# Eight-core DLRM tower: the spread of x0 in five pieces, late weights queued behind chunk 1's rows, and a new order around chunk 1's transposes

## The diff under test

The spread of x0 is loaded in five pieces of two pairs instead of three (2, 3 and 5 pairs), still with one DMA a quadrant, so 20 DMAs a chunk instead of 12. The SP queue issues layer 2's whole weights and four small loads only when chunk 1's gathers have landed. GpSimd's subtraction for layer 2's low weights moves behind chunk 1's `right_rows`. In chunk 0's layer 1 pair 3 (whole) moves from fourth to ninth place, and pair 6 comes in among the first six. The left transposes of chunk 1 still follow pair 2, the right ones still pair 4, which is now the fourth pair. The gathers are counted in four groups; ScalarE repeats the first two ahead of pair 2's `high`, and the other two behind it. The low sums of the first six pairs come four items later, not two, so between the pairs of layer 0. The outputs of layer 0 are taken behind pair 8, six at a time.

```diff
-PIECES = ((0, 2), (2, 5), (5, 10))
-GROUPS = ((0, 2), (2, 9), (9, 10))
+PIECES = ((0, 2), (2, 4), (4, 6), (6, 8), (8, 10))
+GROUPS = ((0, 2), (2, 7), (7, 9), (9, 10))
 LOW_BEHIND = 2
+FIRST_LOW_BEHIND = 4
...
-    (0, "L1"): ((0, None), (1, None), (2, "pool"), (3, None), (4, "pool"), (5, "pool"),
-                (6, "pool"), (7, "tile"), (8, "pool"), (9, "pool")),
+    (0, "L1"): ((0, None), (1, None), (2, "pool"), (4, "pool"), (5, "pool"), (6, "pool"),
+                (7, "tile"), (8, "pool"), (3, None), (9, "pool")),
...
+def low_behind(n):
+    return FIRST_LOW_BEHIND if n < CUT else LOW_BEHIND
 def sums_in_order():
     out = []
     for n, x in enumerate(ITEMS):
         out.append((x, "main"))
-        if n >= LOW_BEHIND and way(ITEMS[n - LOW_BEHIND]):
-            out.append((ITEMS[n - LOW_BEHIND], "low"))
-    return out + [(x, "low") for x in ITEMS[-LOW_BEHIND:] if way(x)]
+        out += [(ITEMS[m], "low") for m in range(n + 1) if m + low_behind(m) == n and way(ITEMS[m])]
+    return out + [(x, "low") for m, x in enumerate(ITEMS) if m + low_behind(m) >= len(ITEMS) and way(x)]
...
-LEFT_ROWS_AFTER = (0, "L1", 1)
+LEFT_ROWS_AFTER = {(0, "L1", 1): range(0, 2), (0, "L1", 2): range(2, len(GROUPS))}
 LEFT_AFTER = (0, "L1", 2)
 RIGHT_AFTER = (0, "L1", 4)
-OUTPUTS_AFTER = {(0, "L1", 7): ((1, "L0"), (0, 1, 2)), (0, "L1", 8): ((1, "L0"), (3, 4, 5)),
-                 (0, "L1", 9): ((1, "L0"), (6,))}
+OUTPUTS_AFTER = {(0, "L1", 8): ((1, "L0"), (0, 1, 2, 3, 4, 5)), (0, "L1", 9): ((1, "L0"), (6,))}
...
             for p in range(len(PIECES)):
                 load_spread(0, p)
+            for n, (at, end) in enumerate(GROUPS):
+                sp.wait_ge(gathered[1][n], 16 * (end - at))
             sp.dma_start(w_sb["L2"][:, :, :], w2).then_inc(whole_in, 16)
...
-            pool.wait_ge(high_w_ready, 2)
-            pool.tensor_tensor(low_w["L2"]..., to_split["L2"], high_w["L2"]..., ALU.subtract)
+            pool.wait_ge(blank_ready, 3)
             for n, (at, end) in enumerate(GROUPS):
                 pool.wait_ge(gathered[1][n], 16 * (end - at))
             pool.tensor_copy(gat[:, 1, GAT:2 * GAT, :], gat[:, 1, 0:GAT, :]).then_inc(twice_ready, 1)
             ...
             pool.tensor_copy(shifted("right"), shifts_of(1)).then_inc(right_rows_ready, 1)
+            pool.wait_ge(high_w_ready, 2)
+            pool.tensor_tensor(low_w["L2"]..., to_split["L2"], high_w["L2"]..., ALU.subtract)
...
-                if item == LEFT_ROWS_AFTER:
+                if item in LEFT_ROWS_AFTER:
                     act.wait_ge(left_done[0], LEFT_COPIES)
-                    for n in range(len(GROUPS)):
+                    for n in LEFT_ROWS_AFTER[item]:
                         repeat_left(1, n)
...
-                for p, (at, _) in enumerate(PIECES):
-                    if item == (0, "L1", at):
-                        dve.wait_ge(spread_in[0][p], 16 * FPT)
+                if item[:2] == (0, "L1"):
+                    dve.wait_ge(spread_in[0][g // 2], 16 * FPT)
```

More of the change, by code:

```diff
@@ L381, in _ @@
                 gather(1, j)
-            pool.wait_ge(high_w_ready, 2)
-            pool.tensor_tensor(low_w["L2"][:, :, :].rearrange("p t s -> p (t s)"), to_split["L2"],
-                               high_w["L2"][:, :, :].rearrange("p t s -> p (t s)").bitcast(F32),
-                               ALU.subtract).then_inc(low_w_ready, 1)
+            pool.wait_ge(blank_ready, 3)
             for n, (at, end) in enumerate(GROUPS):
@@ L395, in _ @@
             pool.tensor_copy(shifted("right"), shifts_of(1)).then_inc(right_rows_ready, 1)
+            pool.wait_ge(high_w_ready, 2)
+            pool.tensor_tensor(low_w["L2"][:, :, :].rearrange("p t s -> p (t s)"), to_split["L2"],
+                               high_w["L2"][:, :, :].rearrange("p t s -> p (t s)").bitcast(F32),
+                               ALU.subtract).then_inc(low_w_ready, 1)
             for item in ITEMS:
@@ L566, in product @@
                 if item == FIRST_OF[1, "L1"]:
-                    for p in range(len(PIECES)):
-                        dve.wait_ge(spread_in[1][p], 16 * FPT)
-                for p, (at, _) in enumerate(PIECES):
-                    if item == (0, "L1", at):
-                        dve.wait_ge(spread_in[0][p], 16 * FPT)
+                    for piece_in in spread_in[1]:
+                        dve.wait_ge(piece_in, 16 * FPT)
+                if item[:2] == (0, "L1"):
+                    dve.wait_ge(spread_in[0][g // 2], 16 * FPT)
                 if way(item) == "tile":
```

## What the kernel has to compute

```python
e = jnp.stack([tbl_f[ids[:, f]] for f in range(39)], axis=1)      # (512, 39, 16)
x0 = xk = e
for idx, (W, b) in enumerate([(w0, b0), (w1, b1), (w2, b2)]):      # W: (39, fields of xk, 128)
    z = relu(jnp.einsum('bhd,bkd,hks->bsd', x0, xk, W) + b[None, :, None])
    if idx != 2:
        xk, rest = z[:, :64, :], z[:, 64:, :]
        direct.append(rest)
    else:
        direct.append(z)
logit = jnp.sum(jnp.concatenate(direct, axis=1), axis=-1)          # (512, 256)
h = relu(jnp.concatenate([logit, dense_ctx], axis=1) @ W_top1 + b_top1)
h = relu(h @ W_top2 + b_top2)
y = h @ W_top3
```

## Where the time went without the edit

| | |
|---|---|
| time, median of 3 (lowest to highest) | 128.69 us (128.64 to 129.08) |
| the profiled execution: own time, span of its slowest core | 128.81 us, 126.6 us |
| spans of all cores | 122.2 to 126.6 us |
| busy, share of the span: PE / DVE / POOL / ACT | 79% / 63% / 62% / 50% |
| PE by the windows view: 36.3 to 43.5 us | 0.00 us busy |
| PE by the windows view: 43.5 to 62.7 us | 19.14 of 19.2 us busy |
| PE by the windows view: 62.7 to 70.7 us | 5.18 of 8.0 us busy |
| PE by the windows view: 70.7 to 86 us | 15.29 of 15.3 us busy |

### Its profile

How to read it: one execution, slowest core, us unless ns; L and a number is a source line. 1 busy time by engine, 2 the same in 40 slices (tenths; PEclk the granted TensorE clock), 3 DMA queues, 4 the chain that set the end, 5 groups by cost and what they waited for, 6 DMA issues and landing times.

```text
span 126.6 us, 1094 instructions; the slowest of 8 cores (122.2 to 126.6 us)
## 1 busy us (share of the span) xinstructions
PE 100.6 (79%) x374; PEld 67.4 (53%) x374; DVE 79.5 (63%) x83; ACT 63.1 (50%) x82; POOL 78.0 (62%) x49
## 2 busy tenths in 40 slices
PE   0039759994840299999955999999999999999992
PEld 0014159982210285955533677666676876766660
DVE  1000094995790025199955898999989899993301
ACT  4001544768500707100899969886998936330200
POOL 1878770578891941930538997789768999910000
PEclk9999977999999559999999999999999999999959
DMA  2797048269997001399997000000000000000000
GB/s 33 248 303 206 6 80 258 29 136 226 254 204 178 6 5 26 51 203 232 220 203 254 3 0 0 5 0 0 0 0 0 0 0 0 0 5 0 0 0 0
DMA packets 4053, 10.67 MB, mean 84 GB/s; under 512 B 1226, under 2 KB 2219, under 8 KB 3644
## 3 DMA queue, kind: packets, MB, share of 16 engines
q1 hardware_dynamic: 3408, 10.45, 33.6%
q0 software_dynamic: 640, 0.16, 1.8%
HBM read 10.44 MB, written 0.16 MB: 84 GB/s over the span
## 4 chain that ended last, share of the span: by engine, by line
PE 60%; POOL 12%; DMA 10%; ACT 9%; issue 6%; DVE 1%; DVEq 0%
PE psum L699 20%; PE psum L689 18%; POOL gat L358 12%; PE psum L707 10%; DMA gat<-table_dram,index 9%; PE psum L662 5%; PE psum L669 3%; ACT high L425 3%; ACT left_rows L410 2%; PE psum L781 2%; ACT psum L462 2%; PE psum L712 2%; DMA ids_sb<-ids_dram 1%; DVE logit L599 1%; ACT left L452 1%
## 5 line engine op out<-in xcount | busy, mean ns | idle before, releaser
L366 POOL TENSOR_TENSOR low<-prod,high 128x1024 fp32r<-128x1024 f32 x21 | 50.0, 2399 | 17.8 <-ACT high L425 17.7
L582 DVE TENSOR_TENSOR prod<-spread,psum 128x1024 f32<-128x1024 f32 x31 | 36.7, 1214 | 2.9 <-ACT psum L462 2.9
L699 PE MATMUL psum<-high,high_w_L 128*128 128x512 f32 x58 | 24.9, 429 | 10.1 <-ACT high L425 10.1
L689 PE MATMUL psum<-prod,w_sb 128*128 128x512 f32 x60 | 28.5, 598 | 2.4 <-DVE prod L556 1.9
L425 ACT ACTIVATE high<-prod 128x1024 fp32r<-128x1024 f32 x21 | 21.9, 1054 | 12.2 <-DVE prod L582 11.8
L358 POOL DMA_INDIRECT gat<-table_dram,index x20 | 20.9, 1046 | 10.3 <-issue 5.5
L699 PE MATMUL psum<-high,low_w_L 128*128 128x512 f32 x58 | 23.3, 402 | 0.0
L707 PE MATMUL psum<-low,high_w_L 128*128 128x512 f32 x58 | 21.6, 453 | 0.0
L699 PEld LDWEIGHTS psum<-high,high_w_L 128*128 128x128 f32 x58 | 11.1, 192 | 16.2 <-issue 9.2
L689 PEld LDWEIGHTS psum<-prod,w_sb 128*128 128x128 f32 x60 | 10.9, 189 | 13.0 <-issue 9.8
L536 DVE TENSOR_TENSOR prod<-left,psum 128x512 f32<-128x512 f32 (+3 forms) x15 | 12.2, 860 | 5.2 <-PE psum L669 5.1
(11 more groups left out here) (46 smaller groups left out, 82.6 us busy)
## 6 DMA issues: line engine op xcount, KB each, us to landing
spread<-x_rows SPq DMA_DIRECT2D x8, 320.0 KB, 8.4
spread<-x_rows SPq DMA_DIRECT2D x8, 192.0 KB, 5.2
spread<-w_split_dram SPq DMA_DIRECT2D x1, 1024.0 KB, 5.9
spread<-x_rows SPq DMA_DIRECT2D x8, 128.0 KB, 3.6
spread<-w_split_dram SPq DMA_DIRECT2D x1, 896.0 KB
w_sb<-w_dram SPq DMA_DIRECT2D x2, 384.0 KB
w_sb<-w0a_dram SPq DMA_DIRECT2D x1, 512.0 KB, 5.0
spread<-w0b_dram SPq DMA_DIRECT2D x1, 512.0 KB, 6.3
```

Of the source, the lines that this page charges most:

```text
L366: pool.tensor_tensor(low[:, h, :, :], prod[:, RING_AT[item] % RING, :, :], high[:, h, :, :].bitcast(F32), ALU.subtract).then_inc(pool_low, 1)
L582: dve.tensor_tensor(to, spread[:, c, g, :].unsqueeze(1).to_broadcast([P, 2, N]), x[c][:, :, :], ALU.mult).then_inc(prod_done, 1)
L689: last = pe.matmul(z[c], w_sb[kind][:, at + t, :], prod[:, RING_AT[item] % RING, t, :], start=starts and t == 0, stop=ends and t == 1)
L699: pe.matmul(z[c], v[kind][:, at + t, :], high[:, h, t, :], start=starts and t == 0 and v is high_w, stop=False)
```

## On the chip

Faster: a run takes 5.1% less time than it did.

The kernel takes 123.28 us, the median of four executions (121.89 to 124.89), against 128.66 us before (128.45 to 129.08); the ratio to the kernel before is 0.9492, with a 95% interval from 0.9437 to 0.9547.

What follows compares the result with a forecast made beforehand. It took TensorE to wait for chunk 1's gathers, then mostly to be the bound. Gains of about 5 and 1.1 us less 0.9 make 5.2; with a little left off, 123.8 us, 121.6 to 126.4 in 8 of 10 cases.

Steps and rivals of the forecast that it cites:

- 3.5 us of work to leave the space behind the last landing: Before the left transposes: pair 2's 0.95 and 2.04 us, and some 0.5 of 1.57 us repeating, come ahead: 3.5 us.
- nothing between the left and the right transposes: There the whole pair leaves, but pair 4's high part leaves TensorE idle about as long: no gain.
- a gain of 1.1 us behind layer 0: In the 8.00 us stretch behind layer 0, pair 3 fills part of TensorE's 2.8 idle us: 1.1 us gained.
- GpSimd's low parts to arrive just ahead of their sums: In layer 0, GpSimd's later low parts stay just ahead of the pairs they stand between; a little left off.
- The step on the transfers: At chunk 1's gathers: 384 KB of late weights at 243 GB/s leave their way, about 1.6 us earlier landing.
- the rival: At chunk 1's gathers: twenty smaller-packet DMAs delay landing to 46 us from 41, gains eaten, 129.8 us; slower 0.07.
- the sum: Over the whole kernel: all gains and losses forecast add to 5.2 us, before a little is left off.
- The loss in the layer-0 stretch: The 9.40 us layer-0 stretch takes in one more main sum and more low sums: 0.9 us lost.

## Looking back

### Why the prediction was right on the time and wrong on one cause

**The main cause.** Chunk 1's left transposes on TensorE start 6.0 us earlier as the mean of the cores, and from the right transposes to the end nothing changed in sum (72.76 us before, 72.63 after). Of these 6.0 us, 3.7 are work that stood behind the last gather's landing and now stands ahead of it (the repeating of most rows, pair 2's high part and its main sum; 3.97 us before, 0.28 after), 2.2 are the landing itself (8.55 us after the last issue before, 6.35 after), and 0.1 the start of the issues. Another 0.85 us came from the left transposes, which now run at full clock (2.93 us before, 2.08 after). Undoing parts bears this out: with pair 2's high part put behind all the rows again the mean span rose by 3.6 of the 7.0 us that were gained, with x0 spread in three pieces again it rose by 3.3 us. The parts lean on each other, so these don't add up: with the new order alone 1.25 us of work still stood behind the landing, with the five pieces and the moved weights alone 2.98 us, with both 0.28.

**What was right.** The prediction said 123.8 us, with 121.6 to 126.4 as its range; 123.28 was measured. The ratio to the kernel before, 0.9492, makes the gain 6.5 us where 4.9 were forecast; the steps below say where the rest came from.
- It took 3.5 us of work to leave the space behind the last landing. It was 3.7 as the mean of the cores. The high part and the main sum left as it said; of the repeating it counted 0.5 us, and on the slowest cores' chains that fell from 1.57 to 0.37.
- It expected nothing between the left and the right transposes, since ScalarE takes pair 4's high part only behind its bank copies. From the one's end to the other's it is 4.64 us in both kernels.
- It expected a gain of 1.1 us behind layer 0, where pair 3 fills idle time. From layer 0's first output to its last it is 5.0 us instead of 6.1 on every core.
- It expected GpSimd's low parts to arrive just ahead of their sums. They do, and only because those sums were moved: with them two items later instead of four TensorE waited twice for GpSimd, 1.9 us, and the mean span rose by 2.7 us.

**What was wrong.** The step on the transfers. It took the earlier landing from the late weights, 384 KB at 243 GB/s, 1.6 us, and named the five pieces as the danger: twenty DMAs of smaller packets would hold the gathers up. The runs show the reverse. With the weights put back in front the landing came only 0.56 us later; with three pieces put back it came 1.50 us later. The two act side by side: with the new order the landing was 8.50 us with three pieces and the weights in front, 7.85 with three and the weights behind, 6.91 with five and the weights in front, and 6.35 with five and the weights behind. So that the total, 2.2 us, lay near the predicted 1.6 was luck, and the rival's sign was wrong. The error was to count only bytes that share a stretch. The gathers' own rows are small, 0.16 MB in all; in these traces they waited for what was queued beside them. A gather of chunk 0 shows the difference, in the chain of the kernel before, where no spread is running:

```profile
13.17 2.44 DMA gat<-table_dram,index
```

A gather of chunk 1, with the spread under way, took 9.09 us from issue to landing on the same core. (The prediction took it for the last one. It is the last but one; the last was issued at 33.02 us and had landed by 41.22, 8.2 us later.)

The records of single DMA packets show what the last gather waited for. In the three runs with three pieces and the weights behind the gathers, the gathers' last packet ended 0.00 to 0.14 us after the spread's last packet, on every core: the last gather landed only when the spread was through. In the kernel before it ended 0.83 us after the spread's, as the mean of the cores, among the late weights. With five pieces it ended ahead of the spread's, by 0.24 us in the kernel after and by 0.62 to 0.88 us in the four other runs with five pieces.

The Trainium skill, "DMA: Bandwidth & Descriptors", section "Queues, rings and completion order", says that each DMA engine takes its queues in turn, a whole packet from one before it goes to the next. By that rule small packets on the spread's queue let a gather's rows through sooner. The runs agree in direction (4176 packets and 6.35 us against 3408 and 7.85 us). They don't prove it, as the slower pace of the issues could act too: with the issues of three pieces spread over 7.2 us instead of 5.6 (five pieces: 9.1), the first gathers landed nearly as early as with five pieces, and the last one as late as with three (7.76 us). Whether smaller packets or the wider spacing let the last gather through stays open.

**What was missing or mis-sized.** The left transposes' return to full clock, 0.85 us, wasn't in the sum. Before, TensorE had been idle for the 7.20 us from 36.3 to 43.5 us, and its granted clock was 0.50 over pair 2's main sum (the 1.2 GHz level) and 0.59 over the left transposes, a mix of the 1.2 and the 2.4 GHz level; after, the idle time is broken up by pair 2's main sum and the clock is 1.00, the 2.4 GHz level. "TensorE: Matmul & The Clock Gate" of the Trainium skill, "What's actually happening", says that the throttled clock is the default and activity releases it; the trace agrees, with 0.50 right behind the idle time and 1.00 from 53.3 us on. That it is the clock, core 3 of the kernel before shows, where it was back at 1.00 by then; the same main sum and the same left transposes in its chain:

```profile
41.47 1.17 PE psum L699 x4
42.64 1.81 PE psum L662 x16
```

On the slowest core they took 2.04 and 3.02 us. So some 0.9 us of the 2.04 that the prediction moved out of the way was a price of the low clock too. The loss in the layer-0 stretch was put at 0.9 us; from the right transposes' end to layer 0's first output it grew from 9.47 to 10.14 us on the two cores where the clock fell only behind that stretch, and to 10.86 us on the slowest core, where it fell to 0.81 within it: 0.7 us for the added sums and as much again for the clock.

### What to carry to other kernels

List what stands behind the last of several transfers that land one by one, on every engine that works in order, and ask of each piece which of them it needs; here a group boundary and one moved operation took 2.7 us off the chain by themselves, and 3.7 with the smaller pieces. Size a transfer's wait from its own rows with and without the traffic beside it, not from the bytes alone: cutting a bulk load into smaller DMAs let small gathers land 1.5 us sooner, where moving 384 KB out of their way gave 0.6. And when work is moved behind another engine's, move what waits for it as well: the low sums would have cost 2.7 us where they stood.

### What the runs showed of the hardware

In the profiled execution of the kernel after, TensorE's granted clock falls to 0.81 while it is busy without a gap, on the cores of both dies: at 56 to 60 us on all eight cores, at 60 to 64 us only on those of die 0 (die 1: 0.95 to 1.00). That is neither of the levels 1.2 and 2.4 GHz. The windows view of cores 3 (die 0) and 7 (die 1), where the third number from the end is the clock:

```profile
57.20:64.10 6.90, 6.90 (x22) 4.30 (x21) 3.85 (x4) 6.69 (x10) 2.98 (x2) 0.81 0.75 203
...
57.20:64.10 6.90, 6.83 (x24) 4.24 (x23) 5.28 (x5) 5.99 (x8) 4.60 (x2) 0.90 0.37 126
```

The traces of the kernel before and of the eight variants don't show that level: in stretches of 4 us between 52 and 68 us their cores stand at 1.00, but for one stretch of one core at 0.93. "TensorE: Matmul & The Clock Gate" of the Trainium skill, "Seeing it yourself", names a peak-current limiter that takes a whole die to 13/16 of 2.4 GHz; the level (0.8125) and its falling on all cores of a die agree with the trace. That it holds while the load lasts, as the section also says, this trace doesn't bear out: from 68 to 72 us all cores of die 0 stand at 0.99 or 1.00 again, with TensorE of core 3 busy for 10.86 of the 10.90 us from 64.1 to 75 us. The lower level cost the slowest core some 0.7 us of the layer-0 stretch (10.86 against 10.14 us on the cores where it fell only behind that stretch); from layer 0's first output to its last it cost nothing, as every core took 5.0 us there, at either level.

The 1.2 GHz level comes back at the end of the span on some cores, in both kernels: from the last `logit` to the end it is 5.6 to 5.7 us on three cores, and 7.0 to 7.4 us on the five whose clock falls to 0.50 in that stretch, the slowest core of either kernel among them. Neither kernel loses more by it than the other, but a difference of some tenths between mean spans can come from there.
